# Attention products of the second layer on GpSimd alone, with the four engines' turns put in another order

**Profile.** The page is one execution under the profiler, slowest core; times in us unless marked ns, Lnnn a source line. Parts: engine busy times, 40 slices in busy tenths (PEclk is TensorE's granted clock), DMA queues, the critical chain, the costliest instruction groups (busy, mean ns, idle before and its releaser), DMA issues.

```text
span 215.2 us, 5485 instructions
## 1 busy us (share of the span) xinstructions
PE 167.2 (78%) x2176; PEld 126.7 (59%) x2176; DVE 150.7 (70%) x398; ACT 86.7 (40%) x195; POOL 107.5 (50%) x183
## 2 busy tenths in 40 slices
PE   7598679699697898969796978796779577438383
PEld 2355458559446766956694668566557445427272
DVE  7612361478699898869977997799699859675401
ACT  2265513524524625841773197237125304421001
POOL 5110110146497299249905990796479369581100
PEclk9799857979969999999999999999999958957859
DMA  6932559999800000000000000000000000000000
GB/s 170 246 137 63 146 189 233 282 235 230 172 2 3 3 0 3 2 17 0 3 3 14 3 0 3 15 3 2 16 1 2 0 17 0 2 13 3 14 0 14
DMA packets 8477, 12.15 MB, mean 56 GB/s; under 512 B 1539, under 2 KB 7171, under 8 KB 8451
## 3 DMA queue, kind: packets, MB, share of 16 engines
q1 hardware_dynamic: 8196, 11.73, 21.4%
q10 hardware_dynamic: 254, 0.07, 0.1%
HBM read 10.98 MB, written 0.81 MB: 55 GB/s over the span
## 4 chain that ended last, share of the span: by engine, by line
PE 44%; DVE 26%; POOL 17%; issue 7%; ACT 3%; POOLq 0%; ACTq 0%; DVEq 0%
POOL pa L244 8%; PE bank_a L922 7%; PE bank_f L1029 5%; PE bank_e L1007 5%; POOL rstd L360 5%; DVE pq L236 3%; PE bank_f L994 3%; DVE X L623 3%; PE bank_f L1007 3%; PE bank_s L906 3%; PE bank_b L994 3%; DVE bank_d L696 3%; PE bank_e L1016 3%; DVE st L588 2%; POOL ve L358 2%
## 5 line engine op out<-in xcount | busy, mean ns | idle before, releaser
L358 POOL TENSOR_TENSOR ve<-mv,epst 128x1 f32<-128x1 f32 x32 | 7.6, 239 | 89.1 <-DVE mv L592 88.9
L236 POOL TENSOR_TENSOR pq<-QKV 128x288 f32<-128x288 f32 x48 | 39.0, 845 | 1.2 <-ACT QKV L486 1.2
L244 POOL TENSOR_TENSOR pa<-P,QKV 128x288 f32<-128x288 f32 x48 | 38.3, 820 | 2.6 <-ACT P L490 2.6
L696 DVE TENSOR_REDUCE bank_d<-pa 128x36 f32<-128x576 f32 x32 | 23.5, 741 | 2.2 <-POOL pa L244 2.0
L670 DVE TENSOR_REDUCE s<-pq 128x64 f32<-128x576 f32 x32 | 23.4, 730 | 1.1 <-POOL pq L236 1.0
L360 POOL TENSOR_TENSOR rstd<-ve,mhalf 128x1 f32<-128x1 f32 x32 | 20.5, 640 | 2.5
L1029 PE MATMUL bank_f<-wp,y 32*32 32x144 f32 (+1 forms) x320 | 12.2, 296 | 10.9 <-DVE X L623 10.9
L617 DVE TENSOR_TENSOR bank_f<-bank_f,MOD 128x144 f32<-128x144 f32 x16 | 5.0, 314 | 20.9 <-PE bank_f L1007 10.7
L994 PE MATMUL bank_f<-xmT,w1m 128*128 128x128 f32 x64 | 15.1, 324 | 3.1 <-ACT QKV L486 1.8
L1029 PEld LDWEIGHTS bank_f<-wp,y 32*32 32x32 f32 (+1 forms) x320 | 9.5, 109 | 12.2 <-DVE X L623 12.0
L601 DVE SCALAR_TENSOR_TENSOR bank_d<-X,mv,MOD 128x144 f32<-128x144 f32 x32 | 11.8, 376 | 6.3 <-ACT MOD L425 5.7
(11 more groups left out here) (130 smaller groups left out, 402.5 us busy)
## 6 DMA issues: line engine op xcount, KB each, us to landing
MOD<-kept SPq DMA_DIRECT2D x16, 216.0 KB, 5.9
MOD<-kept SPq DMA_DIRECT2D x16, 108.0 KB, 3.4
MOD<-kept SPq DMA_DIRECT2D x24, 54.0 KB, 3.5
wa<-in_wa SPq DMA_DIRECT2D x4, 270.0 KB, 5.4
w<-in_dn SPq DMA_DIRECT2D x2, 360.0 KB, 6.7
w1m<-in_up SPq DMA_DIRECT2D x2, 288.0 KB, 6.0
out<-X SPq DMA_DIRECT2D x8, 72.0 KB, 1.6
X<-in_x SPq DMA_DIRECT2D x1, 432.0 KB, 6.7
```

Source lines behind the costliest of these rows:

```text
L236: return engine.tensor_tensor(pq[:, hs], q.unsqueeze(2).broadcast_to([P, n, H, HD]), k.unsqueeze(1).broadcast_to([P, n, H, HD]), ALU.mult)
L244: return engine.tensor_tensor(pa[:, hs], p.unsqueeze(2).broadcast_to([P, n, HD, H]), v.unsqueeze(1).broadcast_to([P, n, HD, H]), ALU.mult)
L358: nc.gpsimd.tensor_tensor(ve[i][:], mv[i][:, 1:2], epst[:], ALU.add).then_inc(S[f"pool_ve{i}"], 1)
L696: nc.vector.tensor_reduce(o1[:, hs], pa[:, hs], axis=AX.X, op=ALU.add).then_inc(S["dve_o1"], 1)
```

**Starting point.**

- median of 3 executions: 217.42 us (217.34 to 218.3)
- the profiled execution, its span: 217.01 us, 215.2 us
- busy PE, DVE, POOL, ACT: 167.2, 150.7, 107.5, 86.7 us
- DVE sum of one piece, scores and values (lines 670, 696): 730 and 741 ns, x32 each
- DVE maximum and shift of the second layer's scores (674, 678): 376 and 395 ns, x8 each
- DVE gate, residual, statistics, variance (617, 623, 588, 592): 314, 302, 294, 174 ns
- POOL inverse root, two instructions (358, 360): 239 and 640 ns, x32 each
- DVE idle ahead of gates (617) whose input had come late from PE: 10.7 + 10.2 + 9.2 + 1.9 us

**Task.**

```python
def layer(x, c, attention, mlp):                      # c: one condition for each sequence
    sh1, sc1, g1, sh2, sc2, g2 = split(silu(c) @ Wa + ba, 6)
    x = x + g1 * attention(ln(x) * (1 + sc1) + sh1)
    return x + g2 * mlp(ln(x) * (1 + sc2) + sh2)

def attention_0(x):     # causal, over the 32 rows of a sequence, per head
    w = softmax(mask(einsum('bhqd,bhkd->bhqk', q, k) / 3))
    return einsum('bhqk,bhkd->bhqd', w, v) @ Wp + bp

def attention_1(x):     # over the heads, per row
    w = softmax(einsum('nthd,ntkd->nthk', q / 3, k))
    return einsum('nthk,ntkd->nthd', w, v) @ proj_w + proj_b

# mlp of layer 0: silu, of layer 1: gelu; 576 hidden features
```

**Patch.** DVE's two products go, and POOL does all four pieces (8 instructions per tile for the scores and 8 for the values). The pieces come in the orders of `POOL_SCORES` and `POOL_VALUES`. Piece by piece, POOL may now overwrite `pq` and `pa` when DVE has summed that piece of the tile before. POOL now does pieces 0, 2 and 3 of the scores and all values of one tile in the same turn, and piece 1 of the next tile's scores at the end. The turns of DVE, ACT and PE are put in another order, with other lags. `freed` adds waits for buffers that the written order no longer protects, and `project1` and the second layer's `mlp_out`, which share `bank_f`, swap their order: the last matmul of a tile now waits for the residual of the next tile's attention.

```diff
-MAX_LAG = 6
+MAX_LAG = 7
-POOL_PIECES = 6
+POOL_PIECES = 8
+POOL_SCORES, POOL_VALUES = (1, 0, 2, 3), (2, 3, 1, 0)
+SCORES, VALUES = (0, 1, 2, 3), (2, 3, 1, 0)
...
+        def freed(engine, signal, tiles):
+
+            if tiles > 0:
+                engine.wait_ge(S[signal], min(tiles, TILES))
...
             def score_products(t, piece):                      # POOL
                 if not first(t):
-                    pool.wait_ge(S["dve_s1"], t * HG)
+                    pool.wait_ge(S["dve_s1"], (t - 1) * HG + SCORES.index(piece) + 1)
...
             def value_products(t, piece):                      # POOL
                 if not first(t):
-                    pool.wait_ge(S["dve_o1"], t * HG)
+                    pool.wait_ge(S["dve_o1"], (t - 1) * HG + VALUES.index(piece) + 1)
...
-            def score_products(t, piece):                      # DVE
-                dve.wait_ge(S["act_qkv"], t + 1)
-                head_scores(nc.vector, t, slice(piece * HG, (piece + 1) * HG)).then_inc(S["dve_pq"], 1)
-
-            def value_products(t, piece):                      # DVE
-                dve.wait_ge(S["act_p1"], t + 1)
-                head_values(nc.vector, t, slice(piece * HG, (piece + 1) * HG)).then_inc(S["dve_pa"], 1)
...
             def sum_scores(t, piece):                          # DVE
-                if piece < HG - 1:
-                    dve.wait_ge(S["pool_pq"], t * POOL_PIECES + (piece + 1) * HG // HP)
-                else:
-                    dve.wait_ge(S["dve_pq"], t + 1)
+                dve.wait_ge(S["pool_pq"], t * POOL_PIECES + (POOL_SCORES.index(piece) + 1) * HG // HP)
...
             def mlp_out(t, i):                                 # PE
+                if i == 0:
+                    freed(pe, "act_h1", t - 2)
+                if i == 1:
+                    freed(pe, "dve_x2", t + 2)
...
             def project1(t):                                   # PE
-                if not first(t):
-                    pe.wait_ge(S["dve_x3"], t)
+                freed(pe, "act_h1", t)
```

More of the change, by code:

```diff
@@ L218, in build @@
                 "pe_up1 act_h1 pe_dn1 dve_g3 dve_x3 out "
-                "pool_pq dve_pq dve_s1 pool_pa dve_pa dve_o1").split():
+                "pool_pq dve_s1 pool_pa dve_o1").split():
             S[n] = sem(n)
@@ L376, in turn @@
             def turn(i, have):
[L378 to L382, removed]
+                if have(4):
+                    t = i - 4
+                    score_products(t, 0)
+                    score_products(t, 2)
+                    score_products(t, 3)
+                if have(0):
+                    t = i
                     inverse_root(t, 0)
@@ L385, in turn @@
                     rest_of_setup()
-                if have(3):
-                    t = i - 3
-                    inverse_root(t, 1)
                 if have(5):
                     t = i - 5
-                    value_products(t, 2)
+                    inverse_root(t, 3)
                 if have(4):
                     t = i - 4
-                    score_products(t, 0)
-                    score_products(t, 1)
-                    score_products(t, 2)
+                    value_products(t, 2)
                 if have(3):
@@ L401, in turn @@
                     t = i - 4
+                    value_products(t, 3)
+                    value_products(t, 1)
+                if have(2):
+                    t = i - 2
+                    inverse_root(t, 1)
+                if have(4):
+                    t = i - 4
                     value_products(t, 0)
-                if have(5):
-                    t = i - 5
-                    inverse_root(t, 3)
+                if have(3):
+                    t = i - 3
+                    score_products(t, 1)
             pipeline(pool, turn)
@@ L466, in exp_causal @@
             def exp_causal(t):
+                freed(act, "pe_pT", t)
                 act.wait_ge(S["dve_s"], t + 1)
@@ L498, in turn @@
             def turn(i, have):
[L500 to L527, removed]
                 if have(3):
@@ L530, in turn @@
                     copy_qkv(t)
-                if i == 1:
-                    modulation(1)
                 if have(2):
@@ L535, in turn @@
                     copy_norm(t, 1)
+                if have(5):
+                    t = i - 5
+                    gelu_hidden(t)
                 if have(0):
@@ L538, in turn @@
                     copy_norm(t, 0)
-                if have(5):
-                    t = i - 5
-                    gelu_hidden(t)
                 if have(2):
@@ L544, in turn @@
                     tanh_hidden(t)
+                if have(1):
+                    t = i - 1
+                    exp_causal(t)
+                    copy_probs(t)
+                if i == 1:
+                    modulation(1)
+                if have(3):
+                    t = i - 3
+                    exp_heads(t)
+                if have(0):
+                    t = i
+                    spread_keys(t)
+                if i == 0:
+                    copy_direct(1)
+                    modulation(0)
+                if have(1):
+                    t = i - 1
+                    copy_context(t)
+                if have(2):
+                    t = i - 2
+                    copy_norm(t, 2)
+                if have(0):
+                    t = i
+                    copy_queries(t)
+                    spread_values(t)
+                if have(4):
+                    t = i - 4
+                    copy_norm(t, 3)
             pipeline(act, turn)
@@ L631, in causal_shift @@
             def causal_shift(t):
+                freed(dve, "act_p", t)
                 dve.wait_ge(S["dve_mx"], t + 1)
@@ L647, in silu_hidden @@
             def silu_hidden(t):
+                freed(dve, "pe_dn0", t)
                 dve.wait_ge(S["act_th"], t + 1)
@@ L676, in heads_shift @@
             def heads_shift(t):
+                freed(dve, "act_p1", t)
                 dve.wait_ge(S["dve_mx1"], t + 1)
@@ L691, in sum_values @@
                 hs = slice(piece * HG, (piece + 1) * HG)
[L692 to L695, removed]
+                dve.wait_ge(S["pool_pa"], t * POOL_PIECES + (POOL_VALUES.index(piece) + 1) * HG // HP)
                 nc.vector.tensor_reduce(o1[:, hs], pa[:, hs], axis=AX.X, op=ALU.add).then_inc(S["dve_o1"], 1)
@@ L709, in features_to_rows @@
             def features_to_rows(t):
+                freed(dve, "pe_pr1", t)
                 dve.wait_ge(S["dve_y1"], t + 1)
@@ L715, in turn @@
             def turn(i, have):
+                if have(3):
+                    t = i - 3
+                    causal_context(t)
+                if i == 3:
+                    halve_w2()
+                if have(4):
+                    t = i - 4
+                    variance(t, 2)
+                if have(5):
+                    t = i - 5
+                    heads_sum(t)
+                if have(4):
+                    t = i - 4
+                    centre(t, 2)
+                if have(7):
+                    t = i - 7
+                    gate(t, 3)
@@ new lines, in turn @@
+                if have(5):
+                    t = i - 5
+                    heads_sum_inverse(t)
+                if have(6):
+                    t = i - 6
+                    modulate(t, 3)
+                if have(4):
+                    t = i - 4
+                    modulate(t, 2)
+                if have(7):
+                    t = i - 7
+                    residual(t, 3)
+                if have(5):
+                    t = i - 5
+                    sum_values(t, 2)
+                if have(3):
+                    t = i - 3
+                    gate(t, 0)
+                    residual(t, 0)
+                    statistics(t, 1)
+                    variance(t, 1)
@@ new lines, in turn @@
+                if have(5):
+                    t = i - 5
+                    sum_values(t, 3)
+                if have(3):
+                    t = i - 3
+                    centre(t, 1)
+                if have(1):
+                    t = i - 1
+                    centre(t, 0)
+                if have(3):
+                    t = i - 3
+                    modulate(t, 1)
+                if have(1):
+                    t = i - 1
+                    modulate(t, 0)
+                if i == 1:
+                    clear_values(1)
+                    nc.vector.memset(rest1[:], 0.0).then_inc(S["zeros1"], 1)
@@ new lines, in turn @@
+                if have(5):
+                    t = i - 5
+                    sum_values(t, 1)
+                if have(2):
+                    t = i - 2
+                    causal_max(t)
+                if have(5):
+                    t = i - 5
+                    sum_values(t, 0)
+                if have(2):
+                    t = i - 2
+                    causal_shift(t)
+                if have(5):
+                    t = i - 5
+                    heads_context(t)
```

(127 more changed lines are left out.)

**After the run.** Run time went down by 7.9%.

The changed kernel takes 201.0 us (median, 199.25 to 204.38) where the kernel before took 217.86 us in the same runs: a ratio of 0.9206, with a 95% interval of 0.9087 to 0.9326. That is 16.9 us less, and outside the predicted range. The profiled execution took 202.16 us, its span is 200.4 us.

A forecast was written before the change was run, and what follows sets the result against it. POOL's loop was to bound the turn at about 19 us instead of 20.74: 1.7 us in some five turns, 8 us, less a longer drain, net about 6 us, giving 211.5 us (range 204.5 to 217.5).

The forecast's parts named there:

- the written order sets the turn: Middle turns before the change: no engine fills the 20.74 us; the chain walks through all engines, including DVE's 1.26 us score product.
- turns of about 19 us: Middle turns after the change: expected at about 19 us where 20.74 stood, set by POOL's loop.
- GpSimd's loop: POOL's last scores, softmax and first values in one turn: 13.3 us products, 3.9 softmax, two 0.88 roots, about 19 us.
- The softmax: Between a tile's last score and first values on POOL: some 3.9 us with handovers, of which one root fills 0.9.
- the roots: POOL's inverse roots in its loop: two per turn, 0.88 us each.
- some five full or nearly full turns: Middle of the run: 1.7 us saved in each of some five turns, 8 us together.
- a drain that costs 3.3 us: End of the run: last tile's products 3.3 us longer on POOL with nothing beside them; the matmul swap saves some.
- The strongest counter-case: POOL's loop and stalls hold later turns too: 20.5 us middle turns, 3.3 us more drain, about 220 us; slower: chance 0.14.

**Why the prediction was too cautious.**

**Main cause of the measured outcome.** TensorE waited for about 3.1 us of each full turn before and waits for 0.3 us now. This is 2.8 of the 3.5 us by which the full turn got shorter, from 20.74 to 17.20 us, at a granted clock of 1.00 in both. The other 0.65 us is TensorE's busy time for the same matmuls, 17.60 us before and 16.95 now; why it fell is not shown. Over the seven turns the gain is 14.8 us, all of the difference between the two profiled executions (215.2 and 200.4 us).

Both halves of the change have a part in it. With the products alone moved and the old order, the kernel took 218.2 us: the last projection still waited 1.5 us per turn for a residual, and the drain grew by 3.5 us. With the new order alone and DVE's two products kept, it took 215.4 us: at full clock DVE was busy for 18.3 of 19.0 us and held TensorE up, and another turn ran at a clock of 0.92. With two of DVE's steps moved ahead of its value product in that kernel, it took 207.6 us, a ratio of 0.955 where the whole change has 0.921. So the order can give more than half of the gain without the move of the products, once DVE's own program fits it. Which of the many moves in the order ended TensorE's waits was not tried one by one.

**Right: the written order sets the turn.** No engine was full before: TensorE, the busiest, worked for 17.60 of 20.74 us. (The chain of that turn runs through TensorE, DVE and GpSimd, not through all engines: no step of ACT is on it.) With the matmuls of queries and keys done twice in the changed kernel, the turns in the middle grew by 1.7 us for 1.92 us of added work, so TensorE is full now, as no engine was before.

**Wrong: "turns of about 19 us".** This is the step that failed. The prediction took GpSimd's loop for the new limit and put 13.3 us of products into it, besides 3.9 for the softmax between scores and values and two inverse roots of 0.88. The loop is there, but it takes 17.20 us, from one tile's scores at 112.82 us to the next tile's at 130.02 (GpSimd's timeline in the kernel after: start us, us):

```profile
112.82 5.78 POOL L238 TENSOR_TENSOR pq<-QKV 128x288 f32<-128x288 f32 x8
121.49 0.19 POOL L365 TENSOR_TENSOR ve<-mv,epst 128x1 f32<-128x1 f32 x1 [2.90 <-DVE mv L604]
...
122.28 1.54 POOL L246 TENSOR_TENSOR pa<-P,QKV 128x288 f32<-128x288 f32 x2
...
124.69 3.04 POOL L246 TENSOR_TENSOR pa<-P,QKV 128x288 f32<-128x288 f32 x4
...
128.51 1.55 POOL L246 TENSOR_TENSOR pa<-P,QKV 128x288 f32<-128x288 f32 x2
130.02 1.48 POOL L238 TENSOR_TENSOR pq<-QKV 128x288 f32<-128x288 f32 x2
```

The softmax was right: from the end of the last score to the first value it is 122.28 - 118.60 = 3.7 us. So were the roots, 1.7 us for two. The mis-sized term is the products: sixteen of them take 11.8 us here, not 13.3. About 0.9 us of the error is a stall in the means of before, 845 and 820 ns, which the change takes away (761 and 791 ns now). The other 0.6 us is that the recorded times of consecutive products overlap: eight score products of 0.75 us stand within 5.78. The stall shows in these rows of the kernel before, which give the shortest, the median and the longest in ns:

```profile
L236 POOL TENSOR_TENSOR pq<-QKV x48: 744/759/1336, 47.1 to 184.3; 128x288 f32<-128x288 f32 x48
...
L236 DVE TENSOR_TENSOR pq<-QKV x8: 759/1344/1353, 47.1 to 180.4; 128x576 f32<-128x576 f32 x8
```

DVE's score product ran beside GpSimd's: in most tiles it took about 1,344 ns instead of 750, and one of GpSimd's six took 1,271 to 1,336.

The loop of 17.20 us is as long as TensorE's turn, so the two limits lie close together. The loop holds 0.36 us in which DVE waits, within the softmax, for ACT's `th`, which ACT makes from TensorE's results. That TensorE sets the turn and the loop follows rests on the 1.7 us by which the turn grew when TensorE got more work. The prediction also kept TensorE at 17.6 us of work per turn, and it is 16.95.

**Missing: the waits of TensorE.** The prediction counted DVE's and GpSimd's work and never asked which waits of TensorE the new order ends. They were in the trace of before: 1.5 us per turn for the residual ahead of the last projection, 1.0 for the shifted scores ahead of `values`. Both are gone. The other missing term is what DVE's instructions with two inputs cost beside GpSimd. With the new order and DVE's products kept, moving two centre steps (of the normalizations) by two places took the kernel from 215.4 to 207.6 us: behind the product, the pair ran into GpSimd's value products and took 1.71 us instead of 0.65. The changed kernel has neither that stall nor the products' 1.5 us.

**Too low: "some five full or nearly full turns".** All seven intervals between the eight tiles got shorter, by 2.1 us on average and by 3.1 to 3.5 us in the three full ones.

**Not told apart: a drain that costs 3.3 us.** With the products alone moved, the drain did grow by 3.5 us, but TensorE's 174 instructions in it also took 22.1 us against 19.9 before, at a granted clock of 0.72 against 0.81. In the changed kernel it grew by 1.2 us, with TensorE at 22.9 us and 0.73. At nearly the same clock, the drain in the new order is thus 2.2 us shorter than in the old one.

**The strongest counter-case**, 220 us, comes near the 218.2 us of the products alone, but not by its mechanism. It let GpSimd's new loop set turns of 20.5 us; with the products alone moved, the order was the old one and the turns took 19.7 to 19.9 us.

**What to carry to other kernels.**

Before pricing work that moves to another engine, look at the shortest and the median of its instructions and not only the mean: a mean from a stretch where two engines hold each other up prices a stall that the move may end. For a row of instructions of one kind, take the distance from start to start, since their recorded times can overlap. When a pipeline of several engines is put in a new order, list the waits of the engine with the most work and see which of them the order ends; that engine's busy time is the floor of the turn. A part of a change that brings little alone may be held back by a detail: here the new order brought about 1% at first and more than half of the gain with two steps in another place.

**What the runs showed of the hardware.**

In these traces DVE's products and centre steps, which have two inputs from SBUF, and GpSimd's products held each other up. In the first tile of the kernel before, DVE's score product started 0.04 us ahead of GpSimd's: it took 759 ns and GpSimd's 1,336. In the other tiles one of GpSimd's had started first, and DVE's took 1,128 to 1,353 ns. In the kernel with the new order and DVE's products kept, it met none of them and took 749 ns. There a centre step took up to 908 ns beside GpSimd's products, and 374 ns on average once it was moved ahead. Sums over `pq` and `pa`, with one input, kept to 701 to 762 ns in all kernels.

The Trainium skill says in "SBUF — State Buffer", section "Who interferes with whom", that a DVE instruction with two SBUF inputs contends with a GpSimd instruction that reads SBUF, that the port pair shared by the two is an exclusive lock, that the order of issue decides who blocks, and that `tensor_reduce` on trn2 never contends. The trace agrees: the one that started first kept its time in the first tile above, GpSimd's products started 0.06 us ahead of the pair of 1.71 us, and the sums were not held up.

A wait of TensorE can be followed by a lower clock and then cost more than itself. In the changed kernel with one product back on DVE, TensorE waited 1.4 us at one place of a full turn; the 20 matmuls behind it took 3.97 us instead of 2.37, at a granted clock of 0.57. The length of the wait alone does not decide it. With the new order and both of DVE's products kept, TensorE waited 1.65 us at the same place in two turns next to each other: behind the first wait the clock stayed at 1.00, and behind the second it was 0.57 over 4 us, with 0.50 (1.2 of 2.4 GHz) in the middle of them. The kernel before waited 1.5 us at one place, before its last projection, and kept 1.00. What makes the difference was not tried.
